# A gated cross-attention block with a quantised FFN: a new order of the fill of stage one, and another way for its constant row

**Trace summary.** One profiled execution on the slowest core, in us unless ns is written; L12 is line 12 of the kernel. 1 busy time (PEld: TensorE's weight loads), 2 busy tenths in 40 slices (PEclk: granted clock), 3 DMA queues, 4 the chain that ended last, 5 costly groups with the idle time before them and its releaser, 6 DMA issues.

```text
span 361.8 us, 6566 instructions
## 1 busy us (share of the span) xinstructions
PE 349.2 (97%) x2360; PEld 237.2 (66%) x2360; DVE 323.6 (89%) x618; ACT 287.1 (79%) x493; POOL 148.9 (41%) x202
## 2 busy tenths in 40 slices
PE   8989989999999998999999999999999999999995
PEld 2656767887886885554434444444548888888884
DVE  3599999999999978999996967988779999999996
ACT  1376879889886975879789898989799999999520
POOL 2645578778789791069637246540000000000000
PEclk9899999999999999999999999999999999999999
DMA  7999998576312363767679992300292999995226
GB/s 225 371 407 403 395 322 280 200 221 224 119 18 101 119 218 130 321 261 311 285 296 364 339 402 97 111 5 3 101 391 84 361 419 423 427 423 220 89 117 234
DMA packets 25843, 88.97 MB, mean 246 GB/s; under 512 B 2449, under 2 KB 14225, under 8 KB 17362
## 3 DMA queue, kind: packets, MB, share of 16 engines
q1 hardware_dynamic: 25152, 88.09, 64.0%
q10 hardware_dynamic: 658, 0.46, 0.5%
HBM read 57.08 MB, written 31.46 MB: 245 GB/s over the span
## 4 chain that ended last, share of the span: by engine, by line
PE 63%; DVE 19%; ACT 8%; POOL 5%; issue 4%; DVEq 0%; ACTq 0%; POOLq 0%
PE PS L1565 20%; PE PS L1520 15%; PE PS L1395 6%; PE PS L1334 6%; DVE hmax L1112 6%; ACT ring L767 5%; PE PS L1518 4%; PE PS L1319 3%; DVE hmax L897 2%; PE PS L1376 2%; PE PS L1343 2%; DVE ring L1081 2%; PE PS L1355 2%; POOL ring L533 2%; POOL w1q L535 1%
## 5 line engine op out<-in xcount | busy, mean ns | idle before, releaser
L747 ACT ACTIVATE ring<-PS,bias,sc 128x512 f32<-128x512 f32 x128 | 98.9, 779 | 16.5 <-PE PS L1518 4.5
L1112 DVE TENSOR_REDUCE hmax<-ring 128x1 f32<-128x2048 f32 x30 | 66.5, 2271 | 2.7 <-ACT ring L747 2.7
L767 ACT ACTIVATE ring<-ring,sc 128x2048 int16<-128x2048 f32 x29 | 55.6, 1987 | 0.0
L1520 PE MATMUL PS<-mid,w1q 128*128 128x512 bf16 x256 | 55.4, 379 | 0.0
L1518 PE MATMUL PS<-mid,w1q 128*128 128x512 bf16 x244 | 53.7, 379 | 0.5 <-DVE mid L1099 0.5
L1520 PEld LDWEIGHTS PS<-mid,w1q 128*128 128x128 bf16 x256 | 25.0, 98 | 30.2
L1518 PEld LDWEIGHTS PS<-mid,w1q 128*128 128x128 bf16 x244 | 23.6, 98 | 28.8 <-ACT ring L747 0.9
L1565 PE MATMUL PS<-w2q,ring 128*128 128x256 f16 x336 | 39.0, 273 | 0.0
L1242 DVE SCALAR_TENSOR_TENSOR X<-PS,sc,X 128x512 f32<-128x512 f32 x48 | 35.6, 753 | 0.0
L1565 PEld LDWEIGHTS PS<-w2q,ring 128*128 128x128 f16 x336 | 32.9, 98 | 4.0
L1395 PEld LDWEIGHTS PS<-w2q,ring 128*128 128x128 f32 x256 | 29.2, 192 | 6.7 <-issue 6.7
(11 more groups left out here) (157 smaller groups left out, 634.6 us busy)
## 6 DMA issues: line engine op xcount, KB each, us to landing
spilled_hidden<-ring SPq DMA_DIRECT2D x20, 1024.0 KB, 4.5
ring<-spilled_hidden SPq DMA_DIRECT2D x20, 1024.0 KB, 8.7
ring<-in_ctxT SPq DMA_DIRECT2D x8, 1024.0 KB, 4.8
ring<-in_ctx SPq DMA_DIRECT2D x8, 896.0 KB, 9.1
X<-in_x SPq DMA_DIRECT2D x7, 1024.0 KB, 9.5
out<-X SPq DMA_DIRECT2D x7, 1024.0 KB, 9.3
ring<-in_w1T SPq DMA_DIRECT2D x4, 1024.0 KB, 13.1
ring<-in_w2T SPq DMA_DIRECT2D x8, 512.0 KB, 3.5
```

Of the source, the lines that this page charges most:

```text
L747: nc.scalar.activation(ring[:, s * CH + c, (h % CH) * N:(h % CH + 1) * N], PS[:, hidden_bank(s, h), :], ACT.Gelu, scale=SC1, bias=bias1[:, ...
L767: nc.scalar.activation(ring16[:, s * CH + c, 0:CW], ring[:, s * CH + c, :], ACT.Copy, scale=ISH).then_inc(hy_done, n)
L1112: V.tensor_reduce(hmax[:, bass.ds(CH * g + c, 1)], ring[:, s * CH + c, :], AX.X, ALU.max, apply_absolute_value=True).then_inc(hm_done, 1)
L1520: mm = nc.tensor.matmul(hidden.rearrange("p (i t w) -> p i t w", i=NT, t=NT), w, turned_block(g, k), start=(k == 0), stop=(k == NH - 1))
```

**Timings so far.**

| | before |
|---|---|
| time, median of 3 runs | 363.55 us (363.31 to 363.94) |
| span of the profiled execution | 361.8 us |
| PE busy | 349.2 us (97%) |
| VectorE (DVE) busy | 323.6 us (89%) |
| ScalarE (ACT) busy | 287.1 us (79%) |
| GpSimd (POOL) busy | 148.9 us (41%) |
| mean granted TensorE clock | 0.994 |

**Computes.**

```python
def attention(q, k, v, scale):          # per batch and head: 128 x 128 scores over 512 rows
    scores = einsum('bhdn,bhen->bhde', qh, kh) * scale
    return einsum('bhde,bhen->bhdn', softmax(scores, -1), vh)

def xattn(q, k, v, ...):
    att_global = attention(q * wqg + bqg, k * wkg + bkg, v * wvg + bvg, scale)
    att_local  = attention(q * wql + bql, k * wkl + bkl, v * wvl + bvl, scale)
    return 2.0 * (att_global + att_local) * wp + bp

def qlinear(x, w, b):                   # one scale for a whole tensor, from its largest magnitude
    sx, sw = max(abs(x)) / 127, max(abs(w)) / 127
    return (round(x / sx) @ round(w / sw).T + b) * (sw * sx)

x = x + tanh(g_xattn) * xattn(layernorm(x), ctx, ctx, ...)
x = x + tanh(g_ffn) * qlinear(gelu(qlinear(layernorm(x), w1, b1)), w2, b2)
```

**Modification.** The steps of the first batches (the fill) are written out in an order of their own on every engine. In the steps b = 0 to 5, ScalarE copies the constant sums out of PSUM and GpSimd adds the bias to the copy; VectorE does both in one operation in the steps 6 and 7, as it did in all steps before. In every step the four matmuls of the constant row come behind the first two tiles of the value product and ahead of the other two. The matmuls of `gram` run tile by tile and no longer head by head. VectorE takes no weight maxima in step 0 and two in each of the steps 1 to 5, where it took five and one. In the softmax scaling on GpSimd, eight operations over 128 x 128 become two over 128 x 512. Two tiles of batch 2 are normalised by GpSimd. The loads of w1 are issued later.

```diff
--- before.py
+++ after.py
@@ -370,20 +375,19 @@
             load_k(1)
             load_x(2)
             load_cT(0)
-            load_w1(0)
-            load_w1(1)
             load_k(2)
             load_x(3)
             load_cT(1)
-            load_w1(2)
+            load_w1(0)
+            load_w1(1)
             for b in range(2, B):
                 if b + 1 < B:
                     load_k(b + 1)
                 if b + 2 < B:
                     load_x(b + 2)
                 load_cT(b)
-                if b == 2:
-                    load_w1(3)
+                if b < 4:
+                    load_w1(b)
             for q in range(PIECES):
                 load_w2(q)
 
...
@@ -510,9 +516,24 @@
                 pool.wait_ge(rz_done, b + 1)
                 nc.gpsimd.tensor_tensor(rw[:, :], rZ[:, :], wp2[:, :], ALU.mult).then_inc(rw_done, 1)
                 pool.wait_ge(rw_done, b + 1)
-                for j in range(2 * NH):
-                    nc.gpsimd.tensor_scalar(E_sb[:, j, :], E_sb[:, j, :], rw[:, j:j + 1], 1.0,
-                                            ALU.mult, ALU.mult).then_inc(en_done, 1)
+                for g in range(2):
+                    E = E_sb[:, NH * g:NH * g + NH, :]
+                    factors = rw[:, NH * g:NH * g + NH].rearrange("p (h e) -> p h e", e=1).to_broadcast([P, NH, P])
+                    nc.gpsimd.tensor_tensor(E, E, factors, ALU.mult).then_inc(en_done, NH)
+
+            def constant_bias(b):
+
+                pool.wait_ge(scaled, 2 * NH + 3)
+                pool.wait_ge(copied_c, b + 1)
+                nc.gpsimd.tensor_tensor(c_sb, c_sb, bpt, ALU.add).then_inc(row_done, 1)
+
+            def normalise(b, tiles):
+
+                pool.wait_ge(nmr_done, b + 1)
+                pool.wait_ge(g_done, b - 1)
+                for i in tiles:
+                    nc.gpsimd.tensor_scalar(q_sb[b % 2][:, i].rearrange("p h d -> p (h d)"), X[:, b, i, :], rstd1[:, i:i + 1],
+                                            nmr1[:, i:i + 1], ALU.mult, ALU.add).then_inc(qp_done, 1)
 
             def rstd_out(b):
                 if b < B - 1:
@@ -535,7 +556,17 @@
                 nc.gpsimd.tensor_scalar(w1q[:, q * PW:q * PW + PW], w, -MAGIC, 1.0, ALU.add, ALU.mult).then_inc(w1q_done, 1)
 
             pool.wait_ge(consts, 9)
-            for b in range(-2, B + 1):
+            rstd_x(0)
+            key_sum(0)
+            rstd_x(1)
+            key_sum(1)
+            pool.wait_ge(en_done, 8)
+            key_sum(2)
+            constant_bias(0)
+            rstd_x(2)
+            normalise(2, range(2, NT))
+            weighted(1)
+            for b in range(1, B + 1):
                 if b + 2 < B:
                     rstd_x(b + 2)
                 if b == B - 2:
@@ -546,11 +577,13 @@
                     for i in range(NT):
                         nc.gpsimd.tensor_scalar(y_first[:, i].rearrange("p k d -> p (k d)"), X[:, 0, i, :],
                                                 nmean[:, i:i + 1], rstd[:, i:i + 1], ALU.add, ALU.mult).then_inc(yf_done, 1)
-                if 1 <= b < B - 1:
+                if b < B - 1:
                     key_rows(b + 1)
+                if b < B - 2:
+                    constant_bias(b)
                 if b + 2 < B:
                     key_sum(b + 2)
-                if 1 <= b < B - 1:
+                if b < B - 1:
                     rstd_out(b - 1)
                 if b == B - 2:
                     quantise_w1(0)
@@ -565,7 +598,7 @@
                         quantise_w1(q)
                 if b == B:
                     rstd_out(b - 1)
-                if 0 <= b < B - 2:
+                if b < B - 2:
                     weighted(b + 1)
 
 
@@ -635,11 +668,17 @@
                     nc.scalar.activation(out[:, i, :], X[:, b, i, :], ACT.Square, bias=nmean[:, t:t + 1],
                                          accum_out=ssq[:, t:t + 1]).then_inc(sq_done, 1)
 
-            def weights_out(b):
+            def constant_copy(b):
+
+                act.wait_ge(c_done, b + 1)
+                wait(act, o_done, 4 * b)
+                nc.scalar.activation(c_sb, psC, ACT.Copy).then_inc(copied_c, 1)
+
+            def weights_out(b, sets=range(2)):
 
                 act.wait_ge(t_done, b + 1)
                 wait(act, c_done, b)
-                for g in range(2):
+                for g in sets:
                     nc.scalar.activation(Tn_sb[:, NH * g:NH * g + NH, :], psT[:, NH * g:NH * g + NH, :],
                                          ACT.Copy).then_inc(tn_done, 1)
 
...
@@ -695,22 +734,33 @@
                 for h in range(NH):
                     nc.scalar.activation(W2o[:, NH * g + h, :], PS[:, 2 + g, h * P:(h + 1) * P], ACT.Copy,
                                          scale=WQ[g][:, h:h + 1]).then_inc(scaled, 1)
-            left_rows(0)
-            normalise(1)
-            exponentials(0)
             for g in range(2):
                 nc.scalar.activation(bvb[:, NH * g:NH * g + NH, :],
                                      BV[g].rearrange("p (h r) -> p h r", r=1).to_broadcast([P, NH, P]),
                                      ACT.Copy).then_inc(scaled, 1)
             act.wait_ge(spread_done, 3)
+            act.wait_ge(tanh_ready, 1)
             nc.scalar.activation(bpt, psC, ACT.Copy, scale=tg[:, 0:1]).then_inc(scaled, 1)
-            for b in range(B):
+            left_rows(0)
+            normalise(1)
+            exponentials(0)
+            weights_out(0, range(1))
+            left_rows(1)
+            weights_out(0, range(1, 2))
+            local_out(0)
+            exponentials(1, range(NH))
+            constant_copy(0)
+            exponentials(1, range(NH, 2 * NH))
+            normalise(2)
+            squares(0, range(NT))
+            for b in range(1, B):
                 weights_out(b)
-                if 1 <= b < B - 1:
+                if b < B - 1:
                     key_copy(b + 1)
-                if b + 1 < B:
                     left_rows(b + 1)
                 local_out(b)
+                if b < B - 2:
+                    constant_copy(b)
                 if b + 2 < B:
                     normalise(b + 2)
                 if b + 1 < B:
...
@@ -956,63 +1006,64 @@
 
             statistics(0)
             weight_constants()
-            normalise(0)
+            normalise(0, range(2, NT))
             statistics(1)
             dve.wait_ge(blocks_in, 32)
-            for b in range(-1, B):
-                if 1 <= b and b + 2 < B:
+            key_rows(0)
+            columns(0)
+            products(0)
+            normalise(1, range(2, 3))
+            scores(0)
+            normalise(1, range(3, NT))
+            half_weighted(0)
+            half_weighted(1)
+            columns(1)
+            key_rows(1)
+            products(1)
+            tile_statistics(2, range(1))
+            value_weights(0)
+            scores(1)
+            tile_statistics(2, range(1, NT))
+            joined_statistics(2)
+            add_product(0, range(NT - 1))
+            reciprocals(1)
+            add_product(0, range(NT - 1, NT))
+            for b in range(1, B):
+                if b + 2 < B:
                     statistics(b + 2)
                 if b == B - 2:
                     w1_max(range(10, 16))
                 if b + 1 < B:
                     columns(b + 1)
                     products(b + 1)
-                if 1 <= b < B - 2:
-                    w1_max([b + 4])
+                if b < B - 2:
+                    w1_max([2 * b - 2, 2 * b - 1])
                 if b == B - 2:
                     dve.wait_ge(w1_step, 4 * NH)
                     V.tensor_reduce(W1MAX, w1max, AX.X, ALU.max).then_inc(w1_step, 1)
-                if 1 <= b < B - 1:
+                if b < B - 1:
                     largest_square(b - 1)
-                if b == -1:
-                    key_rows(0)
-                    normalise(1)
-                if b == 0:
-                    tile_statistics(2, range(2, 4))
-                    key_rows(1)
-                    joined_statistics(2)
-                    w1_max([0])
                 if b == B - 1:
                     largest_of_tiles(b - 1, range(NT - 1))
                     value_weights(b)
                     constant_row(b)
                     largest_of_tiles(b - 1, range(NT - 1, NT))
-                elif b >= 0:
-                    constant_row(b)
+                else:
                     if b == B - 2:
+                        constant_row(b)
                         w1_scale()
                     value_weights(b)
                 if b + 1 < B:
                     scores(b + 1)
-                if b == -1:
-                    half_weighted(0)
-                    tile_statistics(2, range(0, 1))
-                    half_weighted(1)
-                    tile_statistics(2, range(1, 2))
                 if b == B - 1:
                     dve.wait_ge(ve_done, B - 1)
```

(130 more changed lines are left out.)

**After the run.** Change in run time: +1.6%.

| | before | changed |
|---|---|---|
| median | 363.75 us (363.31 to 364.52) | 369.1 us (367.54 to 372.51) |
| ratio to before | | 1.0155, 95% interval 1.012 to 1.0191 |
| span of the profiled execution | 361.8 us | 370.6 us |

The change makes the kernel slower by 1.6%. Its four runs do not lie close together: 367.54 and 367.73 us with a mean granted TensorE clock of 1.0, 370.46 with 0.99 and 372.51 with 0.984. The profiled execution is the slowest of these, 372.51 us at 0.984. All numbers of a trace are of one execution.

What follows compares the result with a forecast made beforehand. It took each step's value product to wait for VectorE's fold, with the row now added behind that wait: 363.55 - 3.1 (fill) + 6.3 (row), about 366.7 us; it predicted 366.6 us, range 364.7 to 368.4 us.

Steps and rivals of the forecast that it cites:

- the constant row moved out of a wait and onto the path: Value product, steps 1 to 6: the row's matmuls, before inside the fold wait, cost 1.05 us each, 6.3 us lost.
- VectorE ends no earlier: VectorE's fold: constant row (0.69 us) leaves, second weight maximum (0.68 us) comes, so fold and product start stay in place.
- The gain of the fill: Fill, up to step 1: its value product starts at about 46.2 us instead of 49.33, 3.1 us won.
- The strongest way to the other side: Fill wins 4.5 us or more, row costs 0.85 us in five steps, last step returns 0.5: 362.8 us; faster 0.16.

**Why the prediction had the direction right and the size wrong.**

The prediction said 366.6 us (364.7 to 368.4), slower; 369.1 us was measured.

**The main cause: the constant row moved out of a wait and onto the path.** This step held. Each value product needs VectorE's fold of the weights. Before, the four matmuls of the row ran while the fold was still under way; in the changed kernel they stand between the tiles. From the start of the product to the next gram it was 3.80 us and is 5.08 us, while the product starts 9.54 us behind its gram where it started 9.65 us behind. So the step grew from 13.45 to 14.62 us: 1.16 to 1.17 us, where the prediction had 1.05. With that one move made on the kernel before, the step grew to 14.72 us and the kernel took 373.03 us instead of 363.79. With the old steps 1 to 6 put back into the changed kernel (and five maxima cut short), the step was 13.52 us, and runs at full clock took 361.2 us on average, against 367.6 us of the changed kernel at full clock. By these times the new steps cost 6.4 us; the prediction had 6.3.

**VectorE ends no earlier.** This held too. The row's addition (0.69 us) left VectorE, and a second weight maximum (0.68 us) came. With the second maximum cut to 8 columns the step shrank to 14.09 us and runs at full clock to 365.3 us: the product then started 9.01 us behind its gram, so the fold does set its start. Even so the step stayed 0.6 us above the old one, since product and row took 5.08 us there too.

**The gain of the fill: the step that failed.** The prediction let the product of step 1 start 3.1 us earlier, at about 46.2 us, and took TensorE's full clock in the fill for granted. In the profiled run of the changed kernel it started at 49.27 us against 49.33: nothing won. The granted clock was 0.50 from 12 to 16 us, and the first half of the first gram took 2.34 us where the second half took 2.00. In a run that kept its clock, with the same fill and the same steps 1 to 5 (the row put back ahead of the tiles in step 6 alone), the product started at 45.98 us: 3.35 us won. So the start was estimated well for full clock, and the gain is lost when the clock falls. In launch times, with the new fill and the old steps, three runs of ten kept the clock and took 361.2 us on average, 2.5 us won, and seven took 363.5 to 364.5, nothing won. In the kernel before, the clock falls in the opening too (0.50 from 10 to 12 us), but it is back at 14 us and its first gram runs at full clock from 13.83.

That the start agrees so closely at full clock is in part luck, since the prediction's account of the fill left out what stands on its path. Behind the exponentials, the chain of the new order runs through the constant row of batch 0, which ScalarE copies and GpSimd adds to. TensorE stands still for 1.5 us in the middle of the product of step 0 until that row is there, at either clock (1.54 us in the changed kernel, 1.53 in the run that kept its clock), and the gram of batch 2 comes behind it. What this row would cost if VectorE made it was not measured.

That the order of the opening carries the fall into the first gram is shown: with the new fill, the old steps, and the three one-row matmuls put next to each other with the warm-ups behind them, all five runs took 360.84 to 361.91 us. Which of the moved matmuls matters is not.

**A second fall, in step 6, was not foreseen, and its cause stays open.** In the profiled run TensorE stood still there for 1.40 us, and the first two tiles took 3.63 us instead of 2.02, at a granted clock of 0.50. The empty wait alone does not bring it: in three other profiled runs with the row behind two tiles TensorE waited 1.40, 1.40 and 1.56 us in step 6, and the tiles ran at full clock. With the row put back ahead of the tiles in step 6 alone, the one run at a clock of 0.998 took 365.98 us, 1.65 us less than the two runs of the changed kernel at full clock, which is the price of the row there. In how many runs of the changed kernel the fall happens stays open; of four, one had a mean clock as low as 0.984.

**The sum, as measured.** At full clock the changed kernel took 367.54 and 367.73 us, 3.9 us above the 363.75 of before, where the prediction added up 3.2. How the 3.9 splits depends on where the fill is taken to end: 2.5 us won and 6.4 lost by launch times, two parts of one difference, which add up by themselves; or 3.35 us won up to the product of step 1, which leaves some 7.2 us lost behind it. The other two runs took 2.8 and 4.9 us more than the mean of 367.64, with lower clocks, and lift the median by 1.5 us. In the profiled run of 372.51 us the two falls account for the 4.9: 3.3 us by the later start of step 1 (49.27 against 45.98) and 1.6 us by the two tiles of step 6 (3.63 against 2.02). **The strongest way to the other side**, a fill that wins 4.5 us and a row that costs 0.85 us in five steps, did not come about: 2.5 to 3.35 us, and 1.16 us a step.

**What to carry to other kernels.**

Work that fills a wait of the bottleneck engine can be free, and moving it behind the wait charges it in every step, however busy that engine looks on the page: here a row of 1.07 us made each step 1.16 us longer. Look for what ends the wait before moving what fills it. And when the order of an opening is changed, read the granted clock of the first matmuls that count: here two orders of the same one-row matmuls and warm-ups were 2.2 us apart in the median (363.6 and 361.44 us).

**What the runs showed of the hardware.**

TensorE's granted clock fell to 0.50 (1.2 GHz) while matmuls were under way without a gap. With the new fill and the old steps, PE was busy 2.00 of 2.00 us in each stretch from 2 to 16 us of the opening, and the clock was 0.50 from 10 to 16 us; what ran before the fall were matmuls of one row, with a few warm-ups between. Busy time on the page is therefore no sign that the clock will hold.

The order of the instructions does not decide it alone. With the same order of rows and warm-ups, two profiled runs, 365.98 us with the row put back ahead of the tiles in step 6 alone and 365.15 us with the second weight maximum cut short, kept a granted clock of 1.00 from 0 to 20 us. In them the first one-row matmul, behind thirteen warm-ups, began at 5.93 and 5.78 us; in the two whose clock fell (the changed kernel, and the new fill with the old steps) at 7.05 and 6.84 us. Why is open.

The Trainium skill, page "TensorE: Matmul & The Clock Gate", section "What's actually happening", states that "the default state is throttled, and activity releases the throttle". The traces agree with its second half as far as they go: the clock came back under warm-up matmuls or dense ones, such as the first gram (0.81 from 16 to 18 us with the new fill and the old steps, then 1.00). No run here shows the default state. Waits had no steady effect. The clock fell behind waits of 1.36 us (step 0, with the row's place alone changed on the kernel before) and 1.40 us (step 6 of the changed kernel) that followed 32-row matmuls, and held behind waits of 1.40 and 1.56 us in step 6 of other runs. In the steps 2 to 5 of the changed kernel, each with some 0.75 us of waiting, it stayed at 1.00.
